# Routing of a two-layer gated block: each inversion step behind one piece of the folding, and the tiles' experts worked out among the one-hot rows

## What was changed

On TensorE and ScalarE the order of folding pieces and inversion steps is written anew. Before, `fold_between` put up to three pieces ahead of an inversion step, nothing was folded in rounds 6 and 7, and the step that followed piece group q was step q - 1. After, the pieces are spread over all eight rounds and step q follows group q at once; ScalarE does the product for step q + 1 behind group q. On VectorE the twelve instructions that stood behind the last one-hot rows are split in two functions, `tile_edges` behind the rows of step 3 and `tile_experts` behind those of step 5. The two instructions that read the inversion stay at the end.

```diff
--- before.py
+++ after.py
@@ -1016,27 +1016,29 @@
 
             def fold_between(q):
 
-                if q in (0, 1, 3):
-                    g = 4 + q - q // 3
-                    if q == 1:
-                        fold_values(4)
-                    project(g + 1)
-                    if q != 1:
-                        fold_keys(g)
+                if q == 0:
+                    project(5)
+                    fold_keys(4)
+                elif q == 1:
+                    fold_values(4)
                 elif q == 2:
+                    project(6)
                     fold_keys(5)
+                elif q == 3:
                     fold_values(5)
                 elif q == 4:
+                    project(7)
+                elif q == 5:
+                    fold_keys(6)
                     fold_values(6)
-                elif q == 5:
+                elif q == 6:
                     fold_keys(7)
+                elif q == 7:
                     fold_values(7)
 
             for q in range(NRI):
                 fold_between(q)
-                if q >= 1:
-                    invert(q - 1, (q - 1) % 2)
-            invert(NRI - 1, (NRI - 1) % 2)
+                invert(q, q % 2)
 
         @block.scalar
         def _(act):
@@ -1105,25 +1107,31 @@
 
             def fold_between(q):
 
-                if q in (0, 1, 3):
-                    g = 4 + q - q // 3
-                    if q == 1:
-                        fold_values(4)
-                    project(g + 1)
-                    if q != 1:
-                        fold_keys(g)
+                if q == 0:
+                    project(5)
+                    fold_keys(4)
+                elif q == 1:
+                    fold_values(4)
                 elif q == 2:
+                    project(6)
                     fold_keys(5)
+                elif q == 3:
                     fold_values(5)
                 elif q == 4:
+                    project(7)
+                elif q == 5:
+                    fold_keys(6)
                     fold_values(6)
-                elif q == 5:
+                elif q == 6:
                     fold_keys(7)
+                elif q == 7:
                     fold_values(7)
 
+            times_place(0, 0)
             for q in range(NRI):
-                times_place(q, q % 2)
                 fold_between(q)
+                if q + 1 < NRI:
+                    times_place(q + 1, (q + 1) % 2)
 
         @block.vector
         def _(dve):
@@ -1240,20 +1248,30 @@
                                       part[:, which, :, tiles].unsqueeze(3).broadcast_to((P, TOPK, RI, n)),
                                       ALU.is_equal).then_inc(s[done], 1)
 
-            run_inversion(one_hots)
-
-            link(dve.tensor_scalar(sub_of[:, 0:NPAIR], iota[:, 0:NPAIR], float(SUB), None, ALU.mult))
-            link(dve.tensor_scalar(sub_of[:, NPAIR:NST], iota[:, NPAIR:NST], float((SUB - 1) * NPAIR), None, ALU.add))
-            link(dve.tensor_scalar(edges[:, 0, :], ends[ec][:, 0, :], float(SUB), None, ALU.mult))
-            link(dve.tensor_scalar(edges[:, 1, :], ends[ec][:, 1, :], single_at[:, 0:1], None, ALU.add))
-            for i in range(2):
-                link(dve.tensor_tensor(past[:, i, :, :], edges[:, i, :].unsqueeze(1).broadcast_to((P, NST, E)),
-                                       over(sub_of[:, :], E), ALU.is_le))
-            link(dve.tensor_reduce(passed[:, :, :], past[:, :, :, :], AX, ALU.add))
-            link(dve.tensor_scalar(wrapped[:, :], passed[:, 0, :], float(E), -float(E), ALU.is_ge, ALU.mult))
-            link(dve.tensor_tensor(wrapped[:, :], wrapped[:, :], passed[:, 0, :], ALU.add))
-            link(dve.tensor_tensor(wrapped[:, :], wrapped[:, :], passed[:, 1, :], ALU.add))
-            link(dve.tensor_scalar(C.expert[:, :], wrapped[:, :], float(E - 1), None, ALU.min))
+            def tile_edges():
+
+                link(dve.tensor_scalar(sub_of[:, 0:NPAIR], iota[:, 0:NPAIR], float(SUB), None, ALU.mult))
+                link(dve.tensor_scalar(sub_of[:, NPAIR:NST], iota[:, NPAIR:NST], float((SUB - 1) * NPAIR), None, ALU.add))
+                link(dve.tensor_scalar(edges[:, 0, :], ends[ec][:, 0, :], float(SUB), None, ALU.mult))
+                link(dve.tensor_scalar(edges[:, 1, :], ends[ec][:, 1, :], single_at[:, 0:1], None, ALU.add))
+                for i in range(2):
+                    link(dve.tensor_tensor(past[:, i, :, :], edges[:, i, :].unsqueeze(1).broadcast_to((P, NST, E)),
+                                           over(sub_of[:, :], E), ALU.is_le))
+
+            def tile_experts():
+
+                link(dve.tensor_reduce(passed[:, :, :], past[:, :, :, :], AX, ALU.add))
+                link(dve.tensor_scalar(wrapped[:, :], passed[:, 0, :], float(E), -float(E), ALU.is_ge, ALU.mult))
+                link(dve.tensor_tensor(wrapped[:, :], wrapped[:, :], passed[:, 0, :], ALU.add))
+                link(dve.tensor_tensor(wrapped[:, :], wrapped[:, :], passed[:, 1, :], ALU.add))
+                link(dve.tensor_scalar(C.expert[:, :], wrapped[:, :], float(E - 1), None, ALU.min))
+
+            for q in range(NRI):
+                one_hots(q, q % 2)
+                if q == 3:
+                    tile_edges()
+                elif q == 5:
+                    tile_experts()
             dve.wait_ge(s["inv_done"], NRI)
             link(dve.tensor_scalar(tile_first[:, :], ps_inv[:, NSUB:2 * NSUB], float(P), None, ALU.mult))
             link(dve.tensor_tensor(C.token_of[:, :], ps_inv[:, 0:NSUB], tile_first[:, :], ALU.add))
```

## What the kernel has to compute

```python
x = x + tanh(g_xattn[0]) * _L0_xattn_ref(_layernorm(x), ctx_768, Wq, bq, Wk, bk, Wv, bv, Wo, bo)
x = x + tanh(g_ffn[0])   * _L0_ffn_ref(_layernorm(x), Wg, W1, b1, W2, b2)
x = x + tanh(g_xattn[1]) * _L1_xattn_ref(_layernorm(x), ctx_768, w_q, w_kv, w_out, b_out)
x = x + tanh(g_ffn[1])   * _L1_ffn_ref(_layernorm(x), W_in, b_in, W_out, b_out)

def _L0_ffn_ref(x, Wg, W1, b1, W2, b2):       # x: (4, 1024, 256), Wg: (256, 8), F = 1024
    S = sigmoid(xt @ Wg)
    G, I = top_k(S, 2)
    h = gelu(einsum('nd,edf->enf', xt, W1) + b1[:, None, :])
    y = einsum('enf,efd->end', h, W2) + b2[:, None, :]
    combine = zeros((N, E)).at[arange(N)[:, None], I].add(G)
    return einsum('ne,end->nd', combine, y)

def _L1_xattn_ref(query, context, w_q, w_kv, w_out, b_out):   # 16 heads of 64
    q = query @ w_q
    k, v = split(context @ w_kv, 2)
    attn = softmax(einsum('bhqd,bhkd->bhqk', q, k) * 64 ** -0.5)
    return einsum('bhqk,bhkd->bqhd', attn, v).reshape(B, NQ, 1024) @ w_out + b_out
```

## Where the time went without the edit

| | before |
|---|---|
| median of 3 runs | 1214.83 us (1213.11 to 1215.24) |
| profiled execution, its time | 1218.13 us |
| profiled execution, span | 1216.3 us |
| PE busy | 1061.2 us (87%) |
| DVE busy | 907.1 us (75%) |
| ACT busy | 849.1 us (70%) |
| POOL busy | 519.1 us (43%) |
| mean granted TensorE clock | 0.959 |

### One profiled run, no edit

How to read it: one execution, slowest core, us unless ns; L and a number is a source line. 1 busy time by engine, 2 the same in 40 slices (tenths; PEclk the granted TensorE clock), 3 DMA queues, 4 the chain that set the end, 5 groups by cost and what they waited for, 6 DMA issues and landing times. The chain is left out here.

```text
span 1216.3 us, 26248 instructions
## 1 busy us (share of the span) xinstructions
PE 1061.2 (87%) x8873; PEld 778.1 (64%) x8919; DVE 907.1 (75%) x1934; ACT 849.1 (70%) x2413; POOL 519.1 (43%) x508
## 2 busy tenths in 40 slices
PE   5878777777884999999999999749999999779798
PEld 3656556654443777777777777527777777545476
DVE  3988898857635577766666667549999999679798
ACT  3888888864673555665566667548888888459897
POOL 3777777753044122212222111058888888400000
PEclk9899999997996999999999999979999999979899
DMA  5353333218963242333333334244242423000134
GB/s 126 91 129 96 111 103 116 92 40 276 257 179 109 66 99 89 94 116 118 108 119 116 120 108 156 94 163 132 84 138 82 131 89 93 26 1 1 35 113 131
DMA packets 128815, 132.13 MB, mean 109 GB/s; under 512 B 24792, under 2 KB 112973, under 8 KB 128557
## 3 DMA queue, kind: packets, MB, share of 16 engines
q1 hardware_dynamic: 119901, 112.17, 30.4%
q0 software_dynamic: 6480, 17.70, 5.3%
q10 hardware_dynamic: 2304, 0.59, 0.2%
HBM read 82.78 MB, written 47.64 MB: 107 GB/s over the span
## 5 line engine op out<-in xcount | busy, mean ns | idle before, releaser
L1536 ACT ACTIVATE exp_h<-exp_ps_h,exp_b_now 128x256 f32<-128x256 f32 (+1 forms) x320 | 124.4, 439 | 145.1 <-PE exp_ps_h L1473 141.0
L1437 POOL DMA_INDIRECT exp_xg<-xn,all_token_of x71 | 83.2, 1172 | 307.1 <-PE exp_ps_x L1452 292.0
L1473 PE MATMUL exp_ps_h<-exp_xhi,exp_w_now 128*128 128x256 bf16 (+1 forms) x1280 | 197.5, 264 | 7.3 <-DVE exp_xlo L1566 7.3
L1918 ACT ACTIVATE a_z<-a_ps_sc,a_nmx 128x77 f32<-128x77 f32 x512 | 159.2, 368 | 33.7 <-DVE a_nmx L2020 33.7
L1473 PE MATMUL exp_ps_h<-exp_xlo,exp_w_now 128*128 128x256 bf16 (+1 forms) x640 | 162.0, 264 | 0.0
L1641 DVE TENSOR_TENSOR exp_hlo<-exp_h,exp_hhi 128x512 bf16<-128x512 f32 (+1 forms) x160 | 99.2, 632 | 72.3 <-ACT exp_hhi L1540 70.6
L1473 PEld LDWEIGHTS exp_ps_h<-exp_xhi,exp_w_now 128*128 128x128 bf16 x1280 | 120.8, 99 | 22.6 <-issue 9.6
L1486 PE MATMUL exp_ps_y<-moe_w2s,exp_hhi 128*128 x529 | 125.8, 380 | 3.4 <-DVE exp_y L1658 1.3
L1918 ACT ACTIVATION_READ_ACCUMULATOR a_z<-a_ps_sc,a_nmx 128x1 f32 x512 | 128.1, 250 | 0.0
L1885 PE MATMUL a_ps_o<-a_v_now,a_phi 128*128 128x256 bf16 (+1 forms) x640 | 106.6, 273 | 2.3 <-DVE a_plo L2009 2.3
L1869 PE MATMUL a_ps_sc<-a_k_now,a_xhi 128*128 128x462 bf16 (+1 forms) x384 | 98.1, 340 | 2.4 <-DVE a_xlo L1967 2.4
(11 more groups left out here) (269 smaller groups left out, 2680.8 us busy)
## 6 DMA issues: line engine op xcount, KB each, us to landing
a_stage<-in_L_ffn_W_dram SPq DMA_DIRECT2D x64, 256.0 KB, 3.2
y_slots<-exp_y SPq DMA_DIRECT2D x71, 128.0 KB, 1.7
fold_k<-route_kst SPq DMA_DIRECT2D x16, 308.0 KB, 4.3
fold_v<-route_vst SPq DMA_DIRECT2D x16, 308.0 KB
exp_job_in<-fold_k SPq DMA_DIRECT2D x14, 352.0 KB, 3.3
exp_job_in<-fold_v SPq DMA_DIRECT2D x14, 352.0 KB, 3.2
a_x<-in_x_dram SPq DMA_DIRECT2D x32, 128.0 KB, 2.3
x<-a_xo SPq DMA_DIRECT2D x32, 128.0 KB, 1.7
```

The lines of the kernel that those rows point to most:

```text
L1437: pool.indirect_dma_start(out=xg[:, v, u, :], out_offset=None, in_=xn_dram[:, :], in_offset=bass.IndirectOffsetOnAxis(ap=at.bitcast(U32), ...
L1473: mm = pe.matmul(hidden[:, i, f % 2, slots(j)], w1_now[:, v, k, hl, f * P:(f + 1) * P], xx[:, k, slots(j)], start=(q == 0), stop=(q == len ...
L1536: ins = act.activation(h[:, f, slots(j)], hidden[:, i, f % 2, slots(j)], ACT.Gelu_apprx_tanh, bias=b1_now[:, v, f:f + 1])
L1918: ins = act.activation(z[:, u, h * KEYS:(h + 1) * KEYS], ps_sc[:, j, (h - SB[j][0]) * KEYS:(h - SB[j][0] + 1) * KEYS], ACT.Exp, bias=nmx[: ...
```

## Forecast, written ahead of the run

Routing was taken as bound first by folding the second attention's weights, then by a pure latency tail. VectorE would end 8 us earlier, but last stores limit the gain to 5 us: 1214.8 - 5 = 1209.8 us, range 1206.5 to 1213.0.

## On the chip

Change in run time: -0.43%.

The change makes the kernel faster: 1210.93 us median (1206.82 to 1213.94, 16 runs) against 1215.15 us (1209.81 to 1219.96, 16 runs) before. The ratio is 0.9957 with a 95% interval of 0.9944 to 0.9969, that is 5.2 us less (3.8 to 6.8); the two medians as they stand differ by 4.2 us, inside that interval.

What follows compares the result with a forecast made beforehand.

Steps and rivals of the forecast that it cites:

- The new bound: End of routing: the stage also waits for its last stores, landing near 370, next stage at about 370.5 instead of 375.49.
- one term: TensorE in routing: four more inversion steps ahead of the folding's end, about 2 to 3 us less the waits they fill.
- 8 was forecast: End of routing: VectorE's last two instructions end near 367 instead of 374.99, 8 us earlier.
- The rival that was named: Routing: TensorE waits for GpSimd's products inside the folding, which ends 5 to 8 us later; about 1216 us; slower 0.04.

## Review

### Why the prediction was right

- **The main cause of the gain** is that the inversion steps now keep up with the folding. Before, four of the eight were left when the folding ended, and the last two each had to wait for new one-hot rows and GpSimd's products; TensorE ran them at 364.16 (two), 368.35 and 371.08 us. After, one is left and ends at 364.22 us. With the new order on TensorE and ScalarE alone, and VectorE's arithmetic left at the end, the kernel took 1210.27 us against 1215.5 us (ratio 0.9954); with the whole change it took 1210.93 us against 1215.15 us (0.9957).
- **The new bound was forecast, and holds.** It was said that the stage also waits for the landing of its last stores, and that therefore not the whole tail would be won. With the last values stored a second time the kernel took 1213.53 us and the stage was 2.88 us longer; with these values not stored, and an earlier pair's stored twice instead, it took 1206.95 us and the stage was 3.1 us shorter. Of the 10.2 us by which VectorE ends sooner on the clock of the two profiles, the next stage gets 6.35. From the issue of the last stores to the next stage it was 10.61 and 10.14 us in two profiles of the kernel before and 4.64 us with the change, which is 5.5 to 6.0 us.
- **The size was forecast at 5 us and measured at 5.2 us (3.8 to 6.8), but one term was wrong, and one starting value was high.** It was said that four more inversion steps would stand ahead of the end of the folding and make that end about 1 us later. They are three more (four stood there before, seven do now), 2.0 us of matmuls, and they cost next to nothing: the last fold ends 29.29 us after the first one-hot rows with the change and 29.53 us with the order alone, against 30.66 and 29.20 us in two profiles of the kernel before and 28.92 us with the arithmetic alone. The steps filled waits of TensorE for PSUM banks that ScalarE had not yet emptied, 3.7 us before and 1.5 us after. So VectorE ended 10.2 us sooner where 8 was forecast, and the next stage began at 369.14 instead of 370.5 us, although the inversion began 0.75 us later in that profile. The starting value was the stage's length in one profile, 41.92 us from the first rows to the next stage, against 40.03 us in a second profile of the same kernel. In the first, ScalarE waited 0.9 us longer for stores to land, and TensorE's granted clock fell to 0.50 during the last fold, whose eight matmuls took 1.73 us and not 1.09. The two errors point opposite ways, each of a microsecond or two, and that they nearly cancel is luck. That the tail goes and the last stores then end the stage is no luck: it was forecast so, and the runs show it.
- **The arithmetic on VectorE** was given no term of its own in the forecast. Moved alone it shortened the time from the last inversion step to the next stage from 3.3 to 1.04 us, and the kernel took 1212.35 us against 1215.5 us (ratio 0.9982, interval 0.9966 to 0.9999, at the edge of what is measured). With the new order it has nothing left to win: left at the end of VectorE's work it ended 4.7 us ahead of the next stage.
- **The spreading of the pieces over all eight rounds** was hardly needed either. With the pieces grouped as before and only each inversion step put behind its own group, the stretch was 35.05 us against 34.82, and the time ratio 0.9965 (0.9946 to 0.9983), not to be told from the whole change's.
- **The rival that was named**, TensorE waiting inside the folding for GpSimd's products, did not come. Before, TensorE waited 4.2 us for them, all of it in the tail; after, it waited for them not at all.

### What to carry to other kernels

When two chains share an engine's program order, count what of the latency-bound chain is left once the throughput-bound one has ended: that remainder, not the busy time, is the tail, and steps put into the longer chain can cost next to nothing where they fill its waits for banks. Once the tail is gone, look for what the stage's end waits for next; here it was the last stores, 4.64 us from issue to the next stage, and they would have been worth 3 us more. The Trainium skill, page "DMA: Bandwidth & Descriptors", section "Rules for kernel authors", advises to issue a DMA early, compute, and wait for its semaphore late. No run here does that with these stores: the run without them only shows what they cost at the end (31.73 against 34.82 us), and a wait put off to the next stage was not tried, as the stores' source buffers would have to outlive the stage. And read a stage's length from more than one profile before the difference of two is called the gain, and look at the granted clock in each: here the same kernel gave 41.92 and 40.03 us.

### What the runs showed of the hardware

VectorE's one-hot rows of 128x568 took 0.75 us when GpSimd was idle and 1.68 us when they came up about 1 us into GpSimd's product, which took 2.04 to 2.05 us in every profile. Timeline of VectorE and of GpSimd in the kernel before, 333 to 372 us:

```profile
365.99 1.22 DVE L1239 TENSOR_TENSOR route_low_hot<-route_iota,route_part 128x1024 bf16<-128x1024 f32 x1
367.13 1.68 DVE L1239 TENSOR_TENSOR route_high_hot<-route_iota,route_part 128x568 bf16<-128x568 f32 x1
...
369.87 1.10 DVE L1245 TENSOR_SCALAR route_sub_of<-route_iota 128x31 f32<-128x31 f32 x1
```

```profile
366.16 2.05 POOL L888 TENSOR_TENSOR route_high_tok<-route_high_hot,route_iota 128x568 bf16<-128x568 bf16 x1 [5.40 <-DVE route_high_hot L1239]
368.89 2.05 POOL L888 TENSOR_TENSOR route_high_tok<-route_high_hot,route_iota 128x568 bf16<-128x568 bf16 x1 [0.68 <-DVE route_high_hot L1239]
```

The product from 366.16 ends at 368.21, and the rows that were started at 367.13 end 0.60 us after that; the tiny instruction at 369.87 takes 1.10 us and ends at 370.97, as the second product does at 370.94. Rows that began before the product (365.99) kept their 1.22 us beside it. Whether GpSimd was held up in turn is not shown: every product, in all eight profiles, starts while such rows run on VectorE, so that its 2.05 us may hold a wait for them. The Trainium skill, page "GPSIMD Engine Reference", section "8. Key points", says that GpSimd shares its SBUF interfaces with VectorE and that the two contend when a VectorE instruction has two SBUF inputs or runs in a 2-port mode. The rows, which have two inputs, agree; in which mode the tiny instruction ran, the trace does not tell. The reduction of 128x640 numbers, one input, agrees too: in the run with the pieces grouped as before and each step right behind its group it began in the middle of a product and took 0.81 us, as it did with GpSimd idle (0.82 us).
